# Rotary attention: the copy of the second turned tile set between the minima of two heads

**Profile.** The page is one execution under the profiler, slowest core; times in us unless marked ns, Lnnn a source line. Parts: engine busy times, 40 slices in busy tenths (PEclk is TensorE's granted clock), DMA queues, the critical chain, the costliest instruction groups (busy, mean ns, idle before and its releaser), DMA issues. The chain is left out here.

```text
span 4084.4 us, 88921 instructions
## 1 busy us (share of the span) xinstructions
PE 3511.8 (86%) x30527; PEld 2149.4 (53%) x30527; DVE 2711.9 (66%) x7206; ACT 2281.1 (56%) x5536; POOL 2061.4 (50%) x2119
## 2 busy tenths in 40 slices
PE   5999999966768999999999999975947775987668
PEld 1333333325754555555555655554936564675446
DVE  6888888855445777777777777754556664655465
ACT  2777777743324666666666666642435552674367
POOL 3333333227436776777677777756421111665175
PEclk9999999975888999999999999965979897897879
DMA  5433333311561212112121212122632222120001
GB/s 101 61 60 60 60 60 60 59 29 59 173 185 42 53 44 51 47 48 50 45 53 43 52 46 49 49 62 86 202 98 65 63 69 49 25 63 6 1 1 43
DMA packets 418240, 252.22 MB, mean 62 GB/s; under 512 B 251186, under 2 KB 344354, under 8 KB 416642
## 3 DMA queue, kind: packets, MB, share of 16 engines
q1 hardware_dynamic: 409156, 228.56, 24.0%
q0 software_dynamic: 8640, 17.97, 1.3%
HBM read 75.12 MB, written 41.75 MB: 29 GB/s over the span
## 5 line engine op out<-in xcount | busy, mean ns | idle before, releaser
L2498 POOL TENSOR_TENSOR ra_prob<-ra_prob,ra_inverse 128x256 f32<-128x256 f32 (+3 forms) x512 | 630.7, 1253 | 386.9 <-DVE ra_inverse L2714 386.6
L2312 DVE TENSOR_REDUCE ca_mx<-ca_ps_s 128x2 f32<-128x1024 f32 x512 | 600.7, 1211 | 117.6 <-PE ca_ps_s L2184 117.3
L2643 ACT ACTIVATE ra_prob<-ra_ps_s,ra_low 128x128 f32<-128x128 f32 (+3 forms) x1024 | 533.6, 531 | 237.4 <-DVE ra_low L2694 237.4
L2249 ACT ACTIVATE ca_pT<-ca_ps_p 128x512 f32<-128x512 f32 x1024 | 545.1, 600 | 203.3 <-PE ca_ps_p L2194 201.7
L2694 DVE CUSTOM_DVE_ANT_0 ra_ps_s<-ra_ps_s,ra_mask 128x128 f32<-128x128 f32 (+3 forms) x1024 | 475.2, 516 | 46.6 <-PE ra_ps_s L2591 46.4
L2184 PE MATMUL ca_ps_s<-ca_kst,ca_qst 128*128 128x512 bf16 x1024 | 392.8, 389 | 22.7 <-DVE ca_mx L2312 9.6
L2194 PE MATMUL ca_ps_p<-ca_qst,ca_kst 128*128 128x512 bf16 x1024 | 386.5, 382 | 4.2 <-ACT ca_pT L2249 4.2
L2649 ACT COPY ra_probT<-ra_ps_t 128x512 f32<-128x512 f32 x384 | 227.1, 591 | 278.7 <-PE ra_ps_t L2537 278.7
L2537 PE MATMUL ra_ps_t<-ident,ra_prob 128*128 128x128 f32 x2560 | 377.4, 278 | 5.1 <-POOL ra_prob L2498 1.2
L2537 PEld LDWEIGHTS ra_ps_t<-ident,ra_prob 128*128 128x128 f32 x2560 | 289.3, 141 | 124.3 <-issue 59.7
L2591 PE MATMUL ra_ps_s<-ra_kz,ra_qz 64*128 64x128 f32 (+3 forms) x2048 | 347.3, 457 | 3.7 <-DMA ra_kz<-ra_rot 2.8
(11 more groups left out here) (411 smaller groups left out, 7159.5 us busy)
## 6 DMA issues: line engine op xcount, KB each, us to landing
moe_w_own<-moe_w1T SPq DMA_DIRECT2D x142, 256.0 KB
ra_qz<-ra_rot SPq DMA_DIRECT2D x512, 64.0 KB, 2.0
ra_kz<-ra_rot SPq DMA_DIRECT2D x512, 64.0 KB, 2.0
ca_kst<-ca_bounce SPq DMA_DIRECT2D x256, 64.0 KB
ca_bounce<-ca_thirds SPq DMA_DIRECT2D x192, 64.0 KB, 2.8
ca_qst<-ca_bounce SPq DMA_DIRECT2D x64, 192.0 KB
moe_hs<-moe_rows SPq DMA_DIRECT2D x142, 66.0 KB
moe_raw<-in_L_ffn_W SPq DMA_DIRECT2D x32, 256.0 KB
```

Source lines behind the costliest of these rows:

```text
L2249: nc.scalar.activation(pT[:, (NS * hp + u) % PRING, :], ps_p[n % NP][:], ACT.Exp).then_inc(sg["drained"], 1)
L2312: nc.vector.tensor_reduce(mx[:, hm % 2, 2 * j:2 * j + 2], ps_s[m % 2][:].rearrange("p (b k) -> p b k", b=2), AX.X, ALU.max)\
L2498: nc.gpsimd.tensor_tensor(at, at, inverse[:, n % PROB, 2 * tile:2 * tile + 2].unsqueeze(2).broadcast_to([P, 2, keys]), ALU.mult)\
L2643: nc.scalar.activation(prob[:, n % PROB, tile, head, 0:keys], part(n, tile)[:, head, :], ACT.Exp, bias=low[:, n % PROB, at:at + 1], scale= ...
```

**Timings so far.**

- median of three runs: 4069.43 us
- profiled execution: 4086.11 us, span 4084.4 us
- TensorE matmul busy, whole span: 3511.8 us (86%)
- VectorE busy, whole span: 2711.9 us (66%)
- rotary stage, 1340 to 2760 us: TensorE / VectorE / ScalarE / GpSimd busy: 1394.29 / 1020.00 / 869.34 / 1002.02 us of 1420
- granted TensorE clock in that stretch, share of full speed: 0.98
- VectorE copies of turned fills (L2708): 256, 176.2 us, 688 ns each
- VectorE mask and minima (L2694): 1024, 475.2 us, 516 ns each
- transposes of the probabilities (L2537): 2560, 377.4 us, 278 ns each

**Task.**

```python
def _L0_attn_b_ref(x, Wq, Wk, Wv, Wo, bo):      # x: layer-normed, (16, 512, 128)
    b, t, c = x.shape
    h, d = (HEADS, DIM_HEAD)                    # 16, 64
    scale = d ** (-0.5)
    q = split_heads(x @ Wq)
    k = split_heads(x @ Wk)
    v = split_heads(x @ Wv)
    q = apply_rope(q)
    k = apply_rope(k)
    sim = jnp.einsum('bid,bjd->bij', q, k) * scale
    sim = jnp.where(causal[None], sim, -jnp.inf)
    attn = jax.nn.softmax(sim, axis=-1)
    out = jnp.einsum('bij,bjd->bid', attn, v)
    return out.transpose(...).reshape(b, t, h * d) @ Wo + bo
```

**Change tried.** In slot 0 VectorE takes the minima of head 0, copies fill 1, and then takes the minima of head 1. The operations, their number and their shapes stay; no other engine's program is touched. For slots 2 and 3 `minima` takes both heads, as it did.

```diff
-                def minima(t, n):
+                def minima(t, n, heads=(0, 1)):
                     dve.wait_ge(sg["s_in"], visit(n, t) + 1)
                     wait(dve, sg["exp_done"], 2 * TC * (n - PROB + 1))
-                    for head in range(2):
+                    for head in heads:
                         for tile in (0, 1) if t == 0 else (t,):
...
                     if score is not None and t == 0:
-                        minima(0, score)
+                        minima(0, score, heads=(0,))
                     if value is not None and t < 2:
                         fill(2 * t + 1, value)
+                    if score is not None and t == 0:
+                        minima(0, score, heads=(1,))
                     if t == 1 and 0 <= s - SCORE - 1 < PAIRS:
                         invert(s - SCORE - 1, 1)
```

**Outcome.** The edit hardly moved the run time (-0.48%).

The kernel takes 4054.31 us after the change (median of six runs, 4043.02 to 4065.85) against 4074.61 us before (median of six, 4066.49 to 4081.39). The ratio is 0.9952, with a 95% interval of 0.9932 to 0.9972: that is 20.3 us less, and the forecast was 15 us less.

A forecast was written before the change was run, and what follows sets the result against it. TensorE was taken to bound the rotary stage at 11.08 us per pair of heads. 128 pairs x 0.13 us is 17, less a few for pairs that never waited and key transfers, 15 us gained: 4054 us, range 4040 to 4068.

The forecast's parts named there:

- TensorE sets the time in this stage, and its wait for the copy is what the change removes.: Rotary stage: TensorE busy 1394.29 of 1420 us; its transposes wait about 0.26 us each for VectorE's first copy of a pair.
- The stretch read as the stage, 1340 to 2760 us: The window in which the prediction read TensorE's busy time for the rotary stage, 1394.29 of 1420 us.
- The copy can move up with next to no new idle time on VectorE.: VectorE, each pair: the 0.69 us copy can start at about 2124.5 instead of 2125.05 us, as its transposes end at 2124.47.
- Only 0.13 of the 0.25 us is gained, because the next projection waits for the copy of the values.: TensorE's projection behind the transposes: could load at 2125.92 us, but starts at about 2126.04 because it needs ScalarE's copy.
- The copy of the values hangs on head 0's minima, which do not move.: ScalarE's copy of the values, 2125.40 to 2125.98 us, depends on head 0's minima and so stays where it is.
- Head 1's exponentials keep about 0.4 us of slack.: Head 1's minima end 0.69 us later, at about 2125.9 us; ScalarE takes that head's exponentials at 2126.34.
- The feared lengthening by 0.1 us per pair: Rival: late transposes or used-up slack lengthen VectorE's and ScalarE's chain, about 4082 us; chance of slower by over 0.2% 0.06.
- The sum, 128 x 0.13 less a little, 15 us.: Whole rotary stage: 128 pairs x 0.13 us is 17 us, with a few taken off: 15 us gained.
- The 2 us taken off for pairs that never waited and for transfers of keys: Deduction from 17 to 15 us for pairs without the wait and places where transfers of keys bind.
- The time itself, 4054 us.: Whole kernel: predicted 4054 us, range 4040 to 4068, chance 0.77 of being faster by over 0.2%.

**Why the prediction was right.**

The kernel took 4054.31 us after 4074.61, 20.3 us less. The main cause of the gain is that TensorE no longer waits for VectorE's copy of fill 1 before it turns fill 3; the stage where it waited became 16.0 us shorter. (A fill is a PSUM bank full of turned probabilities; fills 1 and 3 use the same bank, so the second can be turned only when the first has been copied out.) That wait was 0.26 us in 125 of the 128 pairs; 0.14 us per pair was gained (11.08 to 10.94 us), and the rest is held back by ScalarE's copy of the values. Three sets of measurements show it. With the old order kept and only that copy shortened, from 0.69 to 0.42 us, the kernel took 4053.3 us against 4071.4 beside it: the whole gain. With the new order kept and TensorE made to wait for head 1's minima as well, it took 4083.5 us, 14.4 more than the kernel before beside it (4069.1): no gain at all. With the copy of the values cut to half, the new order gained another 0.10 us per pair and took 4041.1 us, and the old order gained nothing (4071.5 us, ratio 1.0007 with an interval of 0.9997 to 1.0016).

- **TensorE sets the time in this stage, and its wait for the copy is what the change removes.** Right. The 27.2 us of waits of the weight loads for that copy are gone from the view of waits, and the time from one pair's first scores to the next fell from 11.08 to 10.94 us. Two readings behind this step were loose. The stretch read as the stage, 1340 to 2760 us, runs past its end: the score matmuls start between 1253.6 and 2672.4 us, and from 1260 to 2640 us TensorE was busy for 1373.20 of 1380 us. And this copy was not almost the only one that TensorE waited for: from 1500 to 2700 us the transposes also waited 14.8 us in 58 waits for ScalarE's copy. The change left that wait as it was.
- **The copy can move up with next to no new idle time on VectorE.** Right. It was forecast about 2.0 us after the pair's first scores, before the change it started 2.54 us after them, and it now starts 1.99 us after them, with no idle time before it.
- **Only 0.13 of the 0.25 us is gained, because the next projection waits for the copy of the values.** Right in mechanism and in size: pairs became 0.14 and 0.13 us shorter in turn. The projection was forecast 3.53 us after the first scores and loads at 3.52; the copy of the values ends 0.05 us ahead of it. Halving that copy freed 0.10 us per pair, about the part held back.
- **The copy of the values hangs on head 0's minima, which do not move.** Right, and it is why the copy stands between the two heads. With fill 1 copied ahead of both heads' minima (measured once) the copy started no earlier, head 0's exponentials and the copy of the values came later, a pair took 12.22 us, and the kernel 4217.1 us.
- **Head 1's exponentials keep about 0.4 us of slack.** Right: the minima of head 1 end 3.32 us after the first scores, and the exponentials start at 3.83 as before. The feared lengthening by 0.1 us per pair did not come.
- **The sum, 128 x 0.13 less a little, 15 us.** Slightly low. The stage from its first to its last score matmuls became 16.0 us shorter. The 2 us taken off for pairs that never waited and for transfers of keys were too many: over the whole trace of the kernel before the copy was waited for 125 times, so only three pairs never waited, and the waits of the score loads for keys grew by only 1.2 us, from 8.4 to 9.6. This is the row of all waits for the copy, without a window:

```profile
PEld ra_ps_t L2537 <- DVE ra_probT L2708: 32.4, 125, 0.3
```

- **The time itself, 4054 us.** Met to 0.3 us, and that close a hit is luck. The kernel before was taken at 4069.43 us, the median of three runs, and came to 4074.61 with three more, while six runs of the changed kernel lie between 4043.02 and 4065.85 us. The 4.3 us by which the two profiled runs differ outside the stage, 3.3 of them ahead of it in identical code, are put down to this difference between runs; no experiment looked at them. The interval of the ratio leaves 11 to 28 us, and so does not tell 16 from 20.

**What to carry to other kernels.**

Where one engine is full and repeats the same pattern, price a small wait by what its next operation will wait for instead: list the end of every other thing that operation needs, and take the latest. Then place the producer's work by its consumers' deadlines: a copy that is wanted at once goes ahead of work with slack (head 1's minima had 0.5 us left after it had moved), but not ahead of work that heads another chain (head 0's minima), where the same copy cost 148 us in one run. The Trainium skill, Perfetto Trace Analysis, section Optimization Strategy, says to look for gaps on the engine that should be saturated and for the semaphore that it waits on; the trace agrees, as the gap of 0.25 us that repeated behind VectorE's copy was worth 16.0 us of the stage.

**What the runs showed of the hardware that was not expected.**

A wait of 0.10 us on TensorE can leave no row at all. In the changed kernel the projection waits for the copy of the values in each pair, yet the view of waits has no row for it: the weight loads stand idle for only 0.07 us before the projection (2113.22 to 2113.29), and no row of these views shows an idle time under 0.15 us. TensorE's matmuls count as busy for all of the stretch:

```profile
1800.00:2600.00 800.00, 799.89 (x5034) 482.63 (x5033) 599.09 (x1857) 506.64 (x1530) 579.90 (x486) 1.00 0.20 49
```

(The columns are the window, its us, and then busy us of TensorE's matmuls, its weight loads, VectorE, ScalarE and GpSimd, the granted clock, the share and the GB/s of the DMA.) Shortening that copy still took 13 us from the stage (1402.8 to 1389.7 us), so these 799.89 of 800 us were not all work. The Trainium skill, Perfetto Trace Analysis, section Identifying the Most-Contended Engine, says that matmul busy share is no good measure of how close TensorE is to its limit; the trace agrees.

The sign that is left at this projection is small. Where the projection followed the transposes at once, its weight load starts 0.11 us before its matmul (2126.17 and 2126.28 us in the kernel before, 2107.57 and 2107.68 with half the copy of the values); where it has waited, both start together (2113.29 and 2113.30 us after the change, 2113.98 and 2113.98 with the copy of fill 1 ahead of both heads' minima, where the wait of 1.35 us has a row of its own). It is a sign only for one and the same operation in two kernels: the first scores of each pair start together with their load although no view shows a wait for another engine there ("issue" stands for idle time in which the engine waited for nothing that the profile shows). From the timeline of the kernel before:

```profile
2122.51 0.52 PEld L2591 LDWEIGHTS ra_ps_s<-ra_kz,ra_qz 64*128 64x128 f32 x8 [0.76 <-issue]
2122.51 0.93 PE L2591 MATMUL ra_ps_s<-ra_kz,ra_qz 64*128 64x128 f32 x8
...
2126.28 1.02 PE L2562 MATMUL ra_ps_r<-ra_xT,ra_w 128*128 128x512 f32 x2
```
